# A four-layer graph network: every stage by pairs of chunks

## The diff under test

All stages of all engines step by a "duo" of two chunks instead of one chunk, with one semaphore step for each duo; scans, relus and copies cover 1024 columns (256 instead of 128 in the streamed layers). The two banks pT are one buffer in layers 0 and 3. The masks of layers 0 and 3 come by half, in a ring of four halves; first rows, edge features and stores go by half, and a half's rows are stored once the loads of the half three further on have been issued. A pick's node blocks are cut into ten groups of ten with one matmul each instead of seven groups of fourteen with two, and picks go in sets of two over four banks and four one-hot matrices. The first four picks of layer 1 are summed while its table is made; the first eight chunks of layer 2 are gathered whole by GpSimd. GpSimd waits once for a duo: on the transposes in layers 0 and 3, on the scans in the streamed layers.

```diff
-PICK_GROUPS = 7
+PICK_SPAN = 10
-PICK_AHEAD = 5
-PICK_RING = 4
+PICKS_IN_SET = 2
-def pipeline(eng, stages, turns, loop_turns=None):
...
+def in_steps(stages, count):
+    for step in range(count + max(lag for lag, _ in stages)):
         for lag, stage in stages:
...
+            if lag <= step < count + lag:
+                stage(step - lag)
...
-        first_in = per_pair("first_in")
-        mask_in = per_pair("mask_in")
+        first_in = [sem(f"first_in{i}") for i in range(2)]
+        mask_in = [sem(f"mask_in{i}") for i in range(4)]
...
+        FIRST_SET = {1: 0, 2: 2}
...
+            picked = l in STREAMED and n % RING in PICK_SLOTS and n // CH >= FIRST_SET[l]
+            return [j for j in range(TJ) if not (picked and j == PICK_COLUMN)]
...
+                def load_half(half, l=l):
...
+                    slots = slice(half % 2 * CH, half % 2 * CH + CH)
+                    edges = slice(half * GROUP, (half + 1) * GROUP)
+                    done = CH // 2 * (half - 1)
+                    if half >= 4:
+                        sp.wait_ge(scanned[l], CH // 2 * (half - 3))
+                    sp.dma_start(mask_h[:, half % 4, :],
+                                 same_row[edges].rearrange("(o n) -> o n", o=1).to_broadcast([P, GROUP]))\
+                      .then_inc(mask_in[half % 4], 16)
+                    if half >= 2:
+                        sp.wait_ge(transposed[l], done)
+                    for i in range(CH):
+                        sp.dma_start(G[:, half % 2 * CH + i, :, 64:112], first_view[half * CH + i, :, :, :])\
+                          .then_inc(first_in[half % 2], 16)
+                    if half >= 2:
+                        sp.wait_ge(hidden1[l], done)
...
+                    load_half(0)
+                    for half in range(HALVES + 2):
+                        load_half(half + 1)
+                        if half >= 2:
+                            store_half_rows(half - 2)
...
-                    if n >= RING:
-                        pool.wait_ge((transposed if l in MLP else turned_in)[l], n - (RING - 1))
+                    if n >= RING and n % 2 == 0:
+                        pool.wait_ge((transposed if l in MLP else scanned)[l], (n - RING) // 2 + 1)
...
+            def add_picks(l, picks, g):
+                first, stop = g * SPAN, min((g + 1) * SPAN, B)
+                for i in picks:
+                    last = pe.matmul(pick_sum[i % 4][:, 0:(stop - first) * widths[l]], onehot[i % 4][:, g, :],
+                                     (h if l == 1 else hq)[:, first:stop, :].rearrange("p b d -> p (b d)"),
+                                     start=g == 0, stop=g == PICK_GROUPS - 1)
+                return last
...
+                    pe.wait_ge(sets_marked[l], 2)
+                    for g in range(PICK_GROUPS):
+                        pe.wait_ge(h_made[1], -(-min((g + 1) * SPAN, B) // NODE_BLOCKS))
+                        last = add_picks(l, range(2 * PICKS_IN_SET), g)
+                    last.then_inc(sets_summed[l], 2)
...
+                def transpose_rows(d, l=l, rows_T=rows_T):
...
+                    if d >= 1:
+                        pe.wait_ge(dst_spread[l], d)
+                        pe.wait_ge(src_copied[l], d)
+                    for i in range(2):
+                        o = pT[i][:, :].rearrange("k (p j) -> k p j", j=TJ)
+                        for j in range(TJ):
+                            last = pe.transpose(o[0:rows_T, :, j], G[:, (2 * d + i) % RING, j, 0:rows_T], ident[:, :])
                     last.then_inc(transposed[l], 1)
...
-                stages = {0: [(0, transpose_rows), (1, layer_1), (3, make_rows)],
-                          3: [(0, transpose_rows), (1, layer_1), (3, make_rows), (1, layer_2)]}[l]
-                pipeline(pe, stages, TURNS, 1)
+                in_steps({0: [(3, make_rows), (0, transpose_rows), (1, layer_1)],
+                          3: [(4, make_rows), (0, transpose_rows), (1, layer_1), (2, layer_2)]}[l], DUOS)
...
-                stages = {0: [(0, spread_dst), (2, scan)],
-                          1: [(0, mark_nodes), (PICK_AHEAD - 1, pick), (PICK_AHEAD, turn_in),
-                              (PICK_AHEAD + 1, scan_streams), (PICK_AHEAD + 2, turn_out)],
...
+                stages = {0: [(2, scan), (0, spread_dst)],
+                          1: [(2, turn_out), (0, place_next), (0, turn_in), (1, scan_streams), (0, choose_next)],
+                          2: [(2, turn_out), (0, place_next), (0, turn_in), (1, scan_streams), (0, choose_next)],
+                          3: [(3, scan), (0, spread_dst)]}[l]
+                in_steps(stages, DUOS)
```

More of the change, by code:

```diff
@@ L325, in build @@
         src_copied = per_layer("src_copied", MLP)
[L326 to L330, removed]
+        sets_marked = per_layer("sets_marked", STREAMED)
+        sets_summed = per_layer("sets_summed", STREAMED)
+        first_sets_picked = sem("first_sets_picked")
         turned_out = per_layer("turned_out", STREAMED)
@@ L412, in _, with load_masks @@
                 rows_view = prefix[l].rearrange("(n p j) d -> n p (j d)", p=P, j=TJ)
-                def load_masks(c, l=l):
-                    if c.slot % CH:
+                def load_masks(half, l=l):
+                    if half >= HALVES:
                         return
[L418 to L421, removed]
+                    if half >= 2:
+                        sp.wait_ge(scanned[l], CH // 2 * (half - 1))
@@ L422, in load_masks @@
                     cols = CH * QUAD * TJ
[L423 to L428, removed]
@@ L477, in store @@
[L477 to L488, removed]
+                    mrow, rows = (decay_row, mask_f) if l == 1 else (restart_row, mask_h)
@@ new lines, in load_masks, with load_pick_rows @@
+                    by_stream = mrow.rearrange("(a e) -> a e", a=QUADS)[:, half * cols:(half + 1) * cols]
+                    sp.dma_start(rows[:, 2 * (half % 2), 0:cols],
+                                 by_stream.rearrange("a (o e) -> a o e", o=1).to_broadcast([QUADS, QUAD, cols]))\
+                      .then_inc(stream_mask_in[half % 2], 16)
+                def load_pick_rows(k, l=l):
+                    if k >= SETS:
+                        return
+                    if k >= FIRST_SET[l] + 2:
+                        sp.wait_ge(sets_marked[l], k - 1 - FIRST_SET[l])
+                    cols = PICKS_IN_SET * P
+                    sp.dma_start(mask_f[:, 2 * (k % 2), CHUNK:CHUNK + cols],
+                                 pick_row[k * cols:(k + 1) * cols].rearrange("(o n) -> o n", o=1).to_broadcast([P, cols]))\
+                      .then_inc(pick_row_in[k % 2], 16)
@@ L489, in _, with store_half_rows @@
+                def store_half_rows(half, l=l, rows_view=rows_view):
+                    sp.wait_ge(rows_copied[l], half + 1)
+                    first = half % 2 * CH
+                    sp.dma_start(rows_view[half * CH:(half + 1) * CH, :, :].rearrange("c p w -> p c w"),
+                                 O[:, first:first + CH, 0:TJ * D]).then_inc(rows_stored[half % 2], 16)
                 if l == 2:
-                    sp.wait_ge(onehot_made[1], NP)
+                    sp.wait_ge(sets_marked[1], SETS)
@@ L491, in _ @@
                 if l in STREAMED:
-                    load_pick_rows(0)
-                pipeline(sp, [(RING, store), (0, load if l in MLP else load_streams)], TURNS, 1)
+                    for half in range(2):
+                        load_masks(half)
+                    for half in range(2, 4):
+                        load_pick_rows(half)
+                    for half in range(HALVES + 1):
+                        load_pick_rows(half + 4)
+                        if half >= 1:
+                            load_masks(half + 1)
+                            store_half(half - 1)
+                else:
+                    load_half(0)
+                    for half in range(HALVES + 2):
+                        load_half(half + 1)
+                        if half >= 2:
+                            store_half_rows(half - 2)
@@ L494, in _ @@
                 if l in STREAMED:
-                    for pair in range(PAIRS):
-                        sp.wait_ge(rows_stored[pair], 16 * TURNS * (l + 1))
+                    for half in range(2):
+                        sp.wait_ge(half_stored[half], 16 * TURNS * l)
                     for a in range(QUADS - 1):
@@ L501, in _ @@
                 if l == 0:
+                    sp.wait_ge(pick_stored, 16)
+                    sp.wait_ge(scanned[0], DUOS)
+                    for half in range(2):
+                        load_pick_rows(half, 1)
                     sp.wait_ge(ex_stored, 32)
@@ L520, in _ @@
             sp.wait_ge(out_stored, 16 * NQ)
-            for pair in range(PAIRS):
-                sp.wait_ge(rows_stored[pair], 16 * TURNS * 4)
+            for stored in rows_stored + half_stored:
+                sp.wait_ge(stored, 16 * TURNS * 2)
             for l in (0, 1, 3):
@@ L586, in _ @@
```

(160 more changed lines are left out.)

361 lines of the change are left out of this document (118 added, 243 removed).

## The program it belongs to

```python
h = relu(layernorm(x));  x = x + L0(h)   # msg = relu([h[dst], h[src], ea32] @ W1 + b1) @ W2 + b2; segment_sum by dst
h = relu(layernorm(x));  x = x + L1(h)   # a = softmax of e over the edges of a dst; elu(segment_sum(h[src] * a))
h = relu(layernorm(x));  x = x + L2(h)   # e = (h[dst]-h[src]) @ theta.T + theta_b + phi(h[src]); segment_max(e)
h = relu(layernorm(x));  x = x + L3(h)   # m = relu(relu([h[src], h[dst], ea16] @ W1 + b1) @ W2 + b2) @ W3 + b3; h + segment_mean(m)
```

## Baseline

| | before |
|---|---|
| time, median of 3 runs (lowest to highest) | 9922.59 us (9919.59 to 9926.34) |
| the profiled execution's own time, and its span | 9927.37 us, 9926.1 us |
| TensorE busy | 7070.7 us (71%) |
| VectorE busy | 4812.8 us (48%) |
| ScalarE busy | 1966.8 us (20%) |
| GpSimd busy | 6250.0 us (63%) |
| mean granted clock of TensorE | 0.784 of full speed |

### One profiled run, no edit

The page is one execution under the profiler, slowest core; times in us unless marked ns, Lnnn a source line. Parts: engine busy times, 40 slices in busy tenths (PEclk is TensorE's granted clock), DMA queues, the critical chain, the costliest instruction groups (busy, mean ns, idle before and its releaser), DMA issues.

```text
span 9926.1 us, 78917 instructions
## 1 busy us (share of the span) xinstructions
PE 7070.7 (71%) x22904; PEld 4771.9 (48%) x22904; DVE 4812.8 (48%) x7063; ACT 1966.8 (20%) x4698; POOL 6250.0 (63%) x6577
## 2 busy tenths in 40 slices
PE   0467767766378888888668888888805888888883
PEld 0355555555245555555435555555503555555552
DVE  5244444444545555555555555555543444444443
ACT  4122222222111111111210000000002333333331
POOL 6666666666656566665556666566576666666665
PEclk9766666666689898898868888888856878878886
DMA  7334343433322222222212222222213333333332
GB/s 257 71 85 87 84 86 85 87 84 87 57 51 61 57 59 59 57 61 57 50 42 54 52 51 55 51 54 51 55 32 65 81 80 80 79 81 79 81 80 49
DMA packets 1036650, 703.90 MB, mean 71 GB/s; under 512 B 598898, under 2 KB 943844, under 8 KB 1036100
## 3 DMA queue, kind: packets, MB, share of 16 engines
q1 hardware_dynamic: 808400, 481.97, 17.8%
q0 software_dynamic: 211728, 174.66, 12.5%
q10 hardware_dynamic: 16100, 42.23, 1.1%
HBM read 460.42 MB, written 237.79 MB: 70 GB/s over the span
## 4 chain that ended last, share of the span: by engine, by line
issue 28%; PE 23%; another core or an unknown queue 10%; DVE 6%; POOL 3%; ACT 3%; DMA 0%; DVEq 0%; ACTq 0%; POOLq 0%; SPq 0%
PE pRows L800 5%; PE pOdd L800 5%; PE pRows L854 4%; PE pEven L842 2%; PE pOdd L842 2%; POOL R L596 2%; PE pT L823 2%; PE pOdd L835 2%; PE pEven L835 1%; DVE S L1122 1%; ACT H L703 1%; DVE K L1068 1%; DVE H L1083 1%; POOL first_rows L545 1%
## 5 line engine op out<-in xcount | busy, mean ns | idle before, releaser
L582 POOL DMA_INDIRECT G<-table,idx x3136 | 2966.4, 946 | 1566.4 <-issue 865.9
L582 POOL DMA_INDIRECT G<-table,e_dst x2744 | 2595.5, 946 | 1678.7 <-issue 831.7
L1033 DVE TENSOR_TENSOR_SCAN K<-mask_f,K,pT 48x512 f32<-48x512 bf16 x784 | 1008.0, 1286 | 2615.7 <-remote 1425.4
L854 PEld LDWEIGHTS pRows<-w,S 128*128 128x128 f32 x6272 | 1603.3, 328 | 573.6 <-issue 530.7
L854 PE MATMUL pRows<-w,S 128*128 128x48 f32 x6272 | 1459.2, 388 | 0.4 <-DVE S L1045 0.4
L800 PE MATMUL pRows<-h,K 128*128 128x343 f32 x2744 | 902.3, 479 | 326.9 <-issue 174.6
L823 PE MATMUL pT<-ident,G 128*112 128x128 f32 x3136 | 657.4, 349 | 643.3 <-DMA G<-first_rows 348.0
L800 PE MATMUL pOdd<-h,K 128*128 128x343 f32 x2744 | 900.5, 478 | 199.6 <-issue 179.7
L800 PE MATMUL pRows<-e_all,K 128*128 128x336 f32 x2744 | 903.0, 480 | 183.6 <-issue 174.3
L800 PE MATMUL pOdd<-e_all,K 128*128 128x336 f32 x2744 | 898.6, 477 | 170.1 <-issue 161.7
L823 PEld LDWEIGHTS pT<-ident,G 128*112 128x112 f32 x3136 | 551.1, 195 | 948.4 <-issue 652.2
(11 more groups left out here) (166 smaller groups left out, 6403.9 us busy)
## 6 DMA issues: line engine op xcount, KB each, us to landing
mask_f<-same_row SPq DMA_DIRECT2D x392, 256.0 KB
prefix<-O SPq DMA_DIRECT2D x392, 256.0 KB
G<-first_rows SPq DMA_DIRECT2D x784, 96.0 KB
prefix<-O SPq DMA_DIRECT2D x392, 192.0 KB
G<-table,idx POOLq DMA_INDIRECT x3136
G<-table,e_dst POOLq DMA_INDIRECT x2744
first_rows<-zeros ACTq DMA_DIRECT2D x14, 2688.0 KB
K<-in_ea_dram SPq DMA_DIRECT2D x588, 64.0 KB
```

The costliest lines, as they stand in the source:

```text
L582: pool.indirect_dma_start(rows[:, slot, j, 0:widths[l]], None, table[l], bass.IndirectOffsetOnAxis(ap=at[:, n, j:j + 1], axis=0))\
L854: last = pe.matmul(o, s[:, :, j], (w2_0 if l == 0 else w3_3)[:, :], start=True, stop=True)
L1033: dve.tensor_tensor_scan(K[r, c.slot, :], mask_of(c, r), pT[c.slot % 2][r, :], K[r, (c.slot - 1) % RING, CHUNK - 1:CHUNK], ALU.mult, ALU.add)\
```

## Expected

The prediction took GpSimd's gathers as the floor (at least 7.26 ms), with TensorE pacing layers 1 and 2. From 9923 us it took 285 (layers 1 and 2) and 500 (layers 0 and 3): about 9140 us, between 8850 and 9430.

## On the chip

Change in run time: +3.2%.

| | before | after |
|---|---|---|
| time, median of 8 runs (lowest to highest) | 9929.84 us (9919.59 to 9943.29) | 10256.13 us (10218.42 to 10279.89) |
| ratio to before, 95% interval | | 1.0325 (1.0309 to 1.0341) |
| span of the profiled execution | 9926.1 us | 10224.5 us |

A forecast was written before the change was run, and what follows sets the result against it.

The forecast's parts named there:

- TensorE's gaps taken as a cost of each pass: Layers 1 and 2: 20 passes a pick instead of 28 save 0.5 us a pick, some 200 us over 392 picks.
- The mean clock of 0.89: Layers 1 and 2: TensorE's clock was 0.89 in this stretch, and no more was expected after the change.
- GpSimd still waits: Layers 1 and 2: GpSimd, at 8.7 us a pick, still waits, as TensorE paces the stretch at 10.9 us a pick.
- Four picks fewer in layer 2 and four made during the norm, 85 us: Layers 1 and 2: four picks fewer in layer 2 and four made during the norm ahead of layer 1 give some 85 us.
- 500 of GpSimd's 700 us of waiting were to go: Layers 0 and 3: layer 0 comes within 40 us of GpSimd's floor, layer 3 within 160 us, so 500 us go.
- masks that come late: Layers 0 and 3: masks two halves ahead free the first-row loads from the scan's wait; part of the 500 us.
- TensorE's busy share: TensorE was busy 70% of layer 0 at clock 0.63 and 82% of layer 3 at 0.81, nearly binding layer 3.
- The way to the slower side that was named: Layer 3: transposes and scan share one buffer; at half clock 1806 us busy become some 2900, kernel near 10400; slower had 0.09.

## Looking back

### Why the prediction was wrong

It forecast 9140 us; the kernel took 10256.

**The main cause.** While GpSimd issues indirect DMAs without a pause, TensorE is in the end held to one instruction in 1.40 us, and is let go soon after GpSimd pauses (medians of layer 1: 2.7 us after, 0.8 us before). The change made those runs longer: from 14 or 21 gathers to 28 or 42, since GpSimd waits once for two chunks, and VectorE, which frees its buffers, waits for sums in sets of two. In layer 1 TensorE spent 28% of the time in gaps over 0.95 us after, and 17% before. Layers 1 and 2 together took 289 us more. That the hold comes with the gathers is shown by adding work and by taking it away: four memsets on GpSimd ahead of every 14 gathers took the changed kernel from 10256 to 9732 us and the kernel before from 9930 to 9658 us, nearly all 1.4 us gaps went, and layers 1 and 2 then took 2008 and 2016 us in the one and 2007 in the other; with layer 1's gathers left out TensorE ran at full clock without a gap, 1589 us instead of 2294. That the longer runs account for the whole 289 us is read from the traces: a kernel in which GpSimd waits for a later scan, which was to shorten the runs by itself, still had runs of 36.9 us. Whether the issue of the DMAs or their transfers hold TensorE, and by which path, stays open.

**The step that failed: TensorE's gaps taken as a cost of each pass.** In layers 1 and 2 the prediction rightly saw that TensorE paces the stretch and that its gaps are nearly all issue. It then shared them out over the passes and expected 20 passes instead of 28 to save 200 us. The gaps were not spread over the passes: they came in spells, some 10 or 28 us long after the change, in which only a few passes were made. Between the spells there is no gap to save: the 28 passes of a pick follow each other in 8.10 us before, the 20 in 8.06 us after. So the term was worth 0.04 us a pick and not 0.5, and what the change did to the spells went the other way. The mean clock of 0.89 hid the same thing: full clock in most of the time and half in the spells.

**"GpSimd still waits."** True, and read as harmless. GpSimd's waits were what set TensorE free, so their number mattered and not only their sum: pauses of 5.8 us between runs of 22 us became pauses of 13 us between runs of 37 us.

**Four picks fewer in layer 2 and four made during the norm, 85 us.** The stretches between the layers are 35 us shorter in all; the rest of the term cannot be told apart from the loss inside the layers.

**Layers 0 and 3: 500 of GpSimd's 700 us of waiting were to go.** Layer 0 went from 2216 to 2212 us and layer 3 from 2267 to 2315. The prediction took masks that come late and TensorE's busy share as what binds there. In layer 0 GpSimd waits less often after the change but longer each time. Its waits from 1000 to 2500 us, the first two lines before and the third after:

```profile
POOL G L582 <- remote: 205.4, 78, 2.8
POOL G L582 <- PE pT L823: 22.3, 9, 2.5
POOL G L587 <- remote: 224.8, 66, 3.7
```

The timeline of the kernel after, all engines, shows what the wait is for:

```profile
1518.76 1.73 PE L854 MATMUL pT<-ident,G 128*112 128x128 f32 x8
...
1526.35 0.94 POOL L587 DMA_INDIRECT G<-table,idx  x1 [0.30 <-issue]
...
1530.47 1.02 ACT L704 ACTIVATE K<-pT 48x1024 f32<-48x1024 f32 x1 [5.17 <-remote]
...
1530.71 0.94 POOL L587 DMA_INDIRECT G<-table,idx  x1 [3.42 <-remote]
```

The transposes end at 1520.5 us, but their semaphore step stands in the trace at 1530.45, 3.2 us after GpSimd's last gather ended at 1527.3; ScalarE's copy and GpSimd's next gather, which both wait for it, start right behind. This is the rule: in that stretch each of GpSimd's waits after the change was for transposes that had ended before its last gather did, 7.1 us in the median. Of TensorE's steps for the transposes the trace has 89 in that stretch, and 65 of them stand over 1 us late, 10.3 us in the median of these (before the change 173 of 249, 2.9 us), while every recorded step of ScalarE and VectorE stands within 0.02 us; with layer 1's gathers left out TensorE's came within 0.02 us there. So TensorE's signals are late as its instructions are, and GpSimd ends up waiting for them whatever the masks and the number of steps. No run took the gathers of layer 0 away, and none gave the transposes back their two banks: with the one buffer the next transposes cannot start before the late copies are done, which may be why the signals are later than before.

**Layer 3 lost 48 us by a step that the prediction passed over:** its scan now reads its data from SBUF instead of PSUM. GpSimd's gathers took 1034 ns in the mean of layers 0 and 3, and 12% of those in layer 3 over 1 us; with the scan reading PSUM again their mean was 944 ns and the kernel 67 us faster. The Trainium skill, "SBUF — State Buffer", section "SBUF: two separate sides", says that a VectorE instruction with two SBUF inputs and a GpSimd instruction that reads SBUF take the one port pair in turn, each for a whole instruction. The trace agrees: the scan lasts 2.35 us, and layer 3's 188 long gathers, 2.45 us in the mean, overlap it for 69% of their time, the others for 5%. With the scan from PSUM layer 3 took 2253 us, 14 less than before the change, and GpSimd's waits for late signals were back (311 us from 7800 to 9900 us).

**The way to the slower side that was named did not come about as told.** It had TensorE's clock fall to half in layer 3 because transposes and scan take turns, for 10400 us. Layer 3's clock was 0.78 after and 0.81 before. The taking of turns showed in layer 0 instead (from 1000 to 2500 us the transposes waited 482 us for the scan that spreads the destination's row), at a clock that rose, from 0.63 to 0.71. Nor does the price follow from its terms: 9140 us and the growth from 1806 to 2900 us make 10234. That the time came near 10400 is chance.

### What to carry to other kernels

An engine off the critical path can hold the one on it: where GpSimd gathers in long unbroken runs and TensorE has no slack, look at TensorE's instructions in a window of 50 us, and try a pause of a few us in the runs before anything else; here 3.3 us after every 17.5 made either kernel 2 to 3% faster than the kernel before. Idle time put down to issue should be looked at in place before it is divided by a count of instructions: a mean over a stage showed neither the spells nor the clock in them. And when an operand of a VectorE instruction moves from PSUM to SBUF, look at the mean time of GpSimd's gathers (1034 ns against 944 here).

### What was not expected of the hardware

- TensorE's slow spells began 19.0 us (before) and 27.6 us (after) into a run of gathers, yet after nearly the same number of its own instructions, 126 and 137 in the median of layer 1. That looks like something that fills up by instruction; what it is, no run shows.
- TensorE's semaphore steps came late while GpSimd gathered, 10.3 us in the median of the late ones for the transposes of layer 0 after the change; the recorded steps of ScalarE and VectorE did not (0.02 us or less).
- In a spell the granted clock fell to half: 1.00 from 3430 to 3440 us, 0.61 from 3450 to 3460, and 1.00 again from 3460; 0.50 in the longer spell from 3500 to 3520. The clock followed the spell; the spell began with gaps while the clock was still at 2.4 GHz in most of the stretch (0.88).
- Pauses of 3.3 us were enough, as often as once in 14 gathers: the gaps of 1.2 to 1.6 us in layer 1 went from 349 to 2.
- While GpSimd gathers, the trace itself is short of records: of VectorE's scan steps in layer 1 it has 143 of 170, and all 162 with the gathers left out. The timed executions have a span and a granted clock too, so they were recorded as well. Whether TensorE is held where nothing is recorded is open.
